# A fused bias and Gelu on ScalarE, per chunk, in place of a batched Gelu

## The chip, the cores and the metric

The kernel runs on one core of one Trainium2 chip. A core has TensorE (PE in the profile, with PEld for its weight loads), VectorE (DVE), ScalarE (ACT), GpSimd (POOL) and SyncE (SP). Each engine takes its own instructions in program order, and they are tied together by semaphores alone. The metric is the device time of one execution in microseconds; the kernel before took 2791.91 us, the median of three runs (2785.12 to 2800.44).

## The reference, cut to what matters

The model is attention, then six layers of local attention each followed by a feed-forward part, then a second attention and a mixture of experts. The input is 4 sequences of 512 tokens with 128 features. The change is in the feed-forward part of the six layers, which is computed for each of the 24 pairs of layer and sequence:

```python
def ffn_layer(x, g, bln, W1, b1, W2, b2):
    mu = x.mean(-1, keepdims=True)
    var = ((x - mu) ** 2).mean(-1, keepdims=True)
    xn = (x - mu) / jnp.sqrt(var + 1e-05) * g + bln
    hg = xn @ W1 + b1
    a, gate = jnp.split(hg, 2, -1)
    return a * jax.nn.gelu(gate, approximate=False) @ W2 + b2
```

W1 has 682 columns, so `a` and `gate` have 341 features each. They are kept transposed, features on partitions, in three chunks of 128, 128 and 85 (`FCH`), by 512 tokens.

## The kernel before

The layer stage is a software pipeline written out by hand. One iteration `it` (0 to 23) is one layer of one sequence; it has four slots (`i` = 0 to 3), one per tile of 128 tokens, and `T = 4 * it + i` counts tiles. All five engines have their own function `slot` for the same slot, and the order in it is the order of the work; the loop is `layer_slots`. In the slot of tile T, the scores and the softmax of T are made, the query and key rows of T+1 are rotated and normalised (VectorE and GpSimd), the projection of T+2 is made, and the probabilities of T-1 weigh the values.

The feed-forward part of iteration `it - 2` is laid into slots 0, 1 and 2 of iteration `it`. All of its matrix products use the one PSUM bank 7, one after another, so that each product waits until the one before it has been read out:

- slot 0: TensorE makes gate chunk 0 (`gate`, line L958) late in the slot. ScalarE moves it with its bias to the tile `gates` (`gate(it - 2, 0)`, L1323), and then copies the next iteration's shifted tokens (`shifted`, L1256 and L1257).
- slot 1: ScalarE evicts the transposed keys and queries of this tile (L1284, L1288) and makes two small steps of an inverse root (`guess`, L1276 and L1279). Then it moves gate chunk 1 and gate chunk 2 (L1323). TensorE makes chunk 1 ahead of the mixing product L929, and chunk 2 behind it, once chunk 1 has been moved (semaphore `f_g`); the scores of the tile (L888, L898) and the projections (L855) stand behind chunk 2 on its queue. ScalarE then runs `gelus`: the activation table that holds Gelu is loaded, two Gelus are done in place on `gates` (128x1024 and 85x512, L1329 and L1330), and the table `natural_log_exp_and_others` is loaded again (L1331). Behind them stand the exponentials of this tile's softmax (L1292) and the evictions of the projections (L1262).
- slots 1 and 2: TensorE makes the three plain chunks (L966), VectorE multiplies each with its gate (`hidden`, L1646), and waits for the Gelus by the semaphore `f_ge`.

This is so in the 22 iterations 2 to 23. The parts of the last two iterations (22 and 23) come after the loop, one after the other, with no attention work around them.

An automatic pass puts an activation table load ahead of an activation whose function is not in the table that is loaded at that point; Exp, Ln, Square, Copy and Identity need none in this kernel while `natural_log_exp_and_others` is loaded.

Of the kernel before, what the change touches and what calls it, by code (L numbers as in the profile page):

```python
# [17 lines left out]
ACT = mybir.ActivationFunctionType  # L18
# [30 lines left out]
FCH = [(0, 128), (128, 128), (256, FF - 256)]  # L49
# [29 lines left out]
def build(nc, I, out):  # L79
    with ExitStack() as ctx:  # L80
        def sb(name, shape, dt=F32):
            return ctx.enter_context(nc.sbuf_tensor(name, shape, dt))

        def sem(name):
            return ctx.enter_context(nc.semaphore(name))

        bank = ctx.enter_context(nc.psum_tensor("bank", [P, 8, 512], F32))
# [29 lines left out]
        bias = sb("bias", [P, 16])  # L117
# [7 lines left out]
        lb = sb("lb", [P, 10])  # L125
# [27 lines left out]
        gates = sb("gates", [P, 3, SEQ])  # L153
# [51 lines left out]
        def projections(a, b):  # L205
# [40 lines left out]
            sem(n) for n in ("l_s", "l_mx", "l_e", "l_p", "l_dn", "l_rd", "l_pn", "l_pt"))  # L246
        l_xt, l_xe, l_px, l_pc, l_mm, l_mw, l_m, l_res, l_xf, l_fn = (
            sem(n) for n in ("l_xt", "l_xe", "l_px", "l_pc", "l_mm", "l_mw", "l_m", "l_res", "l_xf", "l_fn"))
        f_h, f_g, f_ge, f_hd, f_y = sem("f_h"), sem("f_g"), sem("f_ge"), sem("f_hd"), sem("f_y")

        m_lg, m_sh, m_ex, m_oh, m_cum, m_ch, m_idx = (
            sem(n) for n in ("m_lg", "m_sh", "m_ex", "m_oh", "m_cum", "m_ch", "m_idx"))
# [6 lines left out]
        LAST = DEPTH * BATCH - 1  # L259
# [28 lines left out]
        def settle(eng):  # L288

            eng.sem_inc(settled, 1)  # L290
# [18 lines left out]
        def ln_squares(act, k):  # L309
            act.wait_ge(ln_c, k + 1)  # L310
            act.activation(sqn[:, :], xc[:, :], ACT.Square).then_inc(ln_sq, 1)
# [824 lines left out]
        def _(act):  # L1136
# [117 lines left out]
            def shifted(it, b):  # L1254

                act.activation(xs[0:64, b % 2, WIN:], zT[0:64, b, :], ACT.Copy).then_inc(l_xs, 1)  # L1256
                act.activation(xs[64:P, b % 2, WIN + 1:], zT[64:P, b, 0:SEQ - 1], ACT.Copy).then_inc(l_xs, 1)  # L1257

            def take(T, i, half):

                act.wait_ge(l_qk, 2 * T + half + 1)
                act.activation(raws(i)[:, half * INNER:(half + 1) * INNER],  # L1262
                               bank[:, 2 - 2 * half:4 - 2 * half, :].rearrange("p a t -> p (a t)"), ACT.Copy).then_inc(l_raw, 1)

            def squares(T, i):
                act.wait_ge(l_raw, 2 * T + 2)
                if not (isinstance(T, int) and T == 0):
                    act.wait_ge(l_ss, T)
                settle(act)
                act.activation(sq, raws(i), ACT.Square).then_inc(l_sq, 1)  # L1270

            def guess(T, i):

                act.wait_ge(l_ss, T + 1)
                settle(act)
                act.activation(small[:, 4, :], small[:, 0, :], ACT.Ln, scale=-2.0).then_inc(l_ln, 1)  # L1276
                act.wait_ge(l_ln, T + 1)
                settle(act)
                act.activation(nrm(i), small[:, 4, :], ACT.Exp, scale=-0.5).then_inc(l_gs, 1)  # L1279

            def keys(T, i):
                act.wait_ge(l_tk, T + 1)
                settle(act)
                act.activation(kw[:, i % 2, :, WIN:], bank[:, 0:2, :].rearrange("p a (c t) -> p (a c) t", t=P), ACT.Copy).then_inc(l_kd, 1)  # L1284

            def queries(T, i):
                act.wait_ge(l_tq, T + 1)
                act.activation(qT[:, i % 2, :, :], bank[:, 2:4, :].rearrange("p a (c t) -> p (a c) t", t=P), ACT.Copy).then_inc(l_qe, 1)  # L1288

            def exponentials(T, i):  # L1290
                act.wait_ge(l_e, T + 1)
                act.activation(probs(i), probs(i), ACT.Exp, scale=8.0).then_inc(l_p, 1)  # L1292

            def weighed(T, it, i, half):

                if half == 0 and i % 2 == 0 and not (isinstance(it, int) and it == 0):
                    act.wait_ge(l_m, 2 * it - 1 + i // 2)
                act.wait_ge(l_px, 2 * T + half + 1)
                settle(act)
                t = (i % 2) * P + half * 64  # L1300
                act.activation(pxs[:, i // 2, :, :, t:t + 64].rearrange("p c r (w t) -> p w (c r) t", w=2),  # L1301
                               bank[:, 4 - 2 * half:6 - 2 * half, :].rearrange("p w (h t) -> p w h t", t=WIN), ACT.Copy).then_inc(l_pc, 1)

            def windows(T, i):
                act.wait_ge(l_xt, T + 1)
                act.activation(xnat[:, i % 2, :, :], bank[:, 4, 0:2 * P].rearrange("p (w d) -> p w d", d=P), ACT.Copy).then_inc(l_xe, 1)

            def shift_ffn(j, b):
                act.wait_ge(l_res, j + 1)
                if not (isinstance(j, int) and j == 0):  # L1310
                    act.wait_ge(f_hd, 3 * j)
                settle(act)
                act.activation(xf[0:64, :], zT[0:64, b, :], ACT.Copy).then_inc(l_xf, 1)
                act.activation(xf[64:P, 1:], zT[64:P, b, 0:SEQ - 1], ACT.Copy).then_inc(l_xf, 1)

            def layer_root(j):
                act.wait_ge(ln_var, LAYER0 + j + 1)
                ln_inverse_root(act, LAYER0 + j, rstd_l, bank[:, 7, :])

            def gate(j, n):  # L1320
                m = FCH[n][1]
                act.wait_ge(f_h, 6 * j + n + 1)
                act.activation(gates[0:m, n, :], bank[0:m, 7, :], ACT.Identity, bias=lb[0:m, 6 + n:7 + n]).then_inc(f_g, 1)  # L1323

            def gelus(j):

                act.wait_ge(f_g, 3 * j + 3)
                settle(act)
                act.activation(gates[:, 0:2, :], gates[:, 0:2, :], ACT.Gelu).then_inc(f_ge, 1)  # L1329
                act.activation(gates[0:FCH[2][1], 2, :], gates[0:FCH[2][1], 2, :], ACT.Gelu).then_inc(f_ge, 1)  # L1330
                act.preload_act_table_set("natural_log_exp_and_others")  # L1331

            def mixed_weights(l, half):
                act.wait_ge(l_mm, 2 * l + half + 1)
# [3 lines left out]
            def slot(it, l, b, i, ahead):  # L1338

                T = it * TILES + i  # L1340
                first, second = isinstance(it, int) and it == 0, isinstance(it, int) and it == 1
                feeds = not (first or second)
                keys(T, i)
                queries(T, i)
                if ahead >= 1:
                    guess(T + 1, (i + 1) % 2)
                if i == 3 and not first:
                    shift_ffn(it - 1, (b - 1) % BATCH)
                if i == 1 and feeds:
                    gate(it - 2, 1)  # L1350
                    gate(it - 2, 2)
                    gelus(it - 2)
                exponentials(T, i)
                if ahead >= 2:
                    take(T + 2, i % 2, 0)
                    take(T + 2, i % 2, 1)
                if i == 3 and not first:
                    ln_squares(act, LAYER0 + it - 1)
                if ahead >= 2:
                    squares(T + 2, i % 2)  # L1360
                if not (first and i == 0):
                    for half in range(2):
                        weighed(T - 1, it if i else it - 1, (i - 1) % TILES, half)
                windows(T, i)
                if i == 3 and not first:
                    layer_root(it - 1)
                if i == 0 and feeds:
                    gate(it - 2, 0)
                if i == 0 and not (isinstance(it, int) and it == LAST):
                    if first or second or (isinstance(it, int) and it == 2):  # L1370
                        act.wait_ge(step_done, LAYER0 + 1)
                    else:
                        act.wait_ge(step_done, LAYER0 + it - 1)
                    act.wait_ge(l_xt, 4 * it) if not first else None
                    settle(act)
                    shifted(it + 1, (b + 1) % BATCH)
                if b == 0 and i >= 2:
                    mixed_weights(l, i - 2)
# [13 lines left out]
                weighed(N - 1, LAST, TILES - 1, half)  # L1392
            for n in range(3):
                gate(LAST - 1, n)
            gelus(LAST - 1)
            shift_ffn(LAST, BATCH - 1)
            ln_squares(act, LAYER0 + LAST)
            layer_root(LAST)
            for n in range(3):
                gate(LAST, n)  # L1400
            gelus(LAST)
            attention(1)
            norm_all_scalar(act, MOE0)
            act.wait_ge(m_tk, 1)
# [20 lines left out]
        def _(dve):  # L1425
# [216 lines left out]
            def hidden(j, n):  # L1642
                m = FCH[n][1]
                dve.wait_ge(f_h, 6 * j + n + 4)
                dve.wait_ge(f_ge, 2 * j + (1, 1, 2)[n])
                dve.scalar_tensor_tensor(out=hT[0:m, n, :], in0=bank[0:m, 7, :], scalar=lb[0:m, 3 + n:4 + n],  # L1646
                                         in1=gates[0:m, n, :], op0=ALU.add, op1=ALU.mult).then_inc(f_hd, 1)

# [218 lines left out]
```

## Time and profile before

| what | value |
|---|---|
| median of three runs | 2791.91 us (2785.12 to 2800.44) |
| the profiled execution | 2800.44 us, span 2798.6 us |
| busy share of the span | PE 79%, DVE 70%, ACT 54%, POOL 53% |
| TensorE's mean granted clock | 0.898 of full |
| instructions on ACT at L1323, L1329, L1330, L1331 | 72; 24 loads and 24 Gelus; 24; 24 loads |

The profiled execution's own time is 1.84 us above its span, and it was the slowest of the three runs. The layer stage takes the middle of the span: the first activation of L1329 starts at 586.3 us and the last at 2201.3 us. Two of its starts that follow each other are some 73 us apart (949.07 and 1023.04 us). Busy shares are averages over three stages with other limits, so the rows below are taken from the layer stage alone.

### The profile page before, as it was taken

What the parts mean: (1) busy time and instruction counts of PE and PEld (TensorE: products, weight loads), DVE (VectorE), ACT (ScalarE), POOL (GpSimd) and SP (SyncE); (2) the same over time, 40 slices, a digit from 0 to 9 for tenths busy, and PEclk for the clock granted to TensorE, in tenths of its full rate; (3) what the DMA queues carried; (4) which work ended last, traced back from release to release, by engine and by line L of the source; (5) the groups of instructions that cost most, each with busy time, mean ns of one, the idle gap of its engine ahead of it and who ended that gap; (6) DMA issues with size and microseconds to landing.
All of it is one profiled execution on the core that took longest, in us unless ns stands there. A gap on an engine that the chain in (4) does not pass through costs nothing.

```text
span 2798.6 us, 53907 instructions
## 1 busy us (share of the span) xinstructions
PE 2209.3 (79%) x21780; PEld 1179.8 (42%) x21780; DVE 1968.2 (70%) x2087; ACT 1508.8 (54%) x1863; POOL 1491.8 (53%) x1031
## 2 busy tenths in 40 slices
PE   4678867898898899888989898889898656787253
PEld 1111124555555555555555555555555211112253
DVE  2666628889888888888888888888886256762101
ACT  2255554666666666666666666666665313556000
POOL 5500017877776777777767767777774152000202
PEclk7688887999999999999999999999999757989586
DMA  4100000000000000100010001000000020000122
GB/s 153 51 18 24 13 1 2 16 2 17 2 10 18 17 2 2 26 17 1 2 26 3 16 2 26 2 17 2 9 2 2 4 79 13 24 24 16 51 70 67
DMA packets 55828, 59.08 MB, mean 21 GB/s; under 512 B 13142, under 2 KB 45012, under 8 KB 55508
## 3 DMA queue, kind: packets, MB, share of 16 engines
q1 hardware_dynamic: 53444, 50.77, 6.0%
q0 software_dynamic: 2128, 4.72, 0.7%
q8 instruction: 182, 2.98, 0.4%
q14 instruction: 74, 0.61, 0.1%
HBM read 44.07 MB, written 11.01 MB: 20 GB/s over the span
## 4 chain that ended last, share of the span: by engine, by line
PE 36%; POOL 18%; issue 18%; DVE 16%; ACT 8%; DMA 2%; SPq 1%; POOLq 0%; ACTq 0%; DVEq 0%
PE bank L731 5%; PE bank L702 4%; PE bank L855 4%; PE bank L919 4%; DVE big L1459 4%; POOL big L576 3%; POOL big L593 3%; PE bank L929 3%; POOL big L577 3%; POOL small L586 3%; DVE big L1565 2%; ACT big L1176 2%; ACT pxs L1301 2%; PE bank L898 1%; DVE small L1559 1%
## 5 line engine op out<-in xcount | busy, mean ns | idle before, releaser
L1459 DVE TENSOR_REDUCE big<-bank 128x1 f32<-128x512 f32 x512 | 328.5, 685 | 208.9 <-PE bank L702 204.3
L598 POOL TENSOR_TENSOR sc<-sc,small 128x1024 f32<-128x1024 f32 x96 | 263.4, 2744 | 366.6 <-DVE small L1601 366.6
L855 PE MATMUL bank<-wqk,xs 128*128 128x512 f32 x768 | 361.5, 613 | 13.0 <-ACT xs L1257 8.3
L929 PE MATMUL bank<-pxs,mw 128*128 128x256 f32 x1536 | 365.6, 381 | 0.0
L1292 ACT ACTIVATE sc<-sc 128x1024 f32<-128x1024 f32 x96 | 101.5, 1057 | 465.4 <-DVE sc L1591 465.3
L929 PEld LDWEIGHTS bank<-pxs,mw 128*128 128x128 f32 x1536 | 290.5, 192 | 101.2 <-issue 70.6
L1176 ACT ACTIVATE big<-bank 128x1024 f32<-128x1024 f32 x256 | 250.1, 1026 | 140.8 <-PE bank L716 138.4
L1565 DVE TENSOR_TENSOR big<-big,rotCl 128x2048 f32<-128x2048 f32 x96 | 226.4, 2358 | 79.3 <-POOL big L577 79.3
L702 PE MATMUL bank<-pxs 48*128 48x512 bf16 x512 | 189.2, 456 | 114.3 <-DVE big L1459 71.4
L1559 DVE TENSOR_REDUCE small<-big 128x32 f32<-128x2048 f32 x96 | 219.0, 2281 | 40.5 <-ACT big L1270 31.1
L1580 DVE TENSOR_TENSOR big<-big,small 128x1024 f32<-128x1024 f32 x192 | 245.1, 1277 | 1.1 <-POOL small L588 1.1
L919 PE MATMUL bank<-sc,xnat 32*128 32x512 f32 x1536 | 204.8, 648 | 43.6 <-ACT big L1262 40.9
L576 POOL TENSOR_TENSOR big<-big,rotSl 128x1024 f32<-128x1024 f32 x96 | 227.6, 2370 | 9.1 <-ACT big L1262 9.0
L577 POOL TENSOR_TENSOR big<-big,rotSl 128x1024 f32<-128x1024 f32 x96 | 227.5, 2370 | 0.0
L593 POOL TENSOR_TENSOR big<-big 128x1024 f32<-128x1024 f32 x96 | 226.3, 2358 | 0.0
L855 PEld LDWEIGHTS bank<-wqk,xs 128*128 128x128 f32 x768 | 140.3, 192 | 165.5 <-issue 157.3
L1301 ACT ACTIVATE pxs<-bank 128x1024 f32<-128x1024 f32 x192 | 185.6, 1019 | 25.9 <-PE bank L919 22.5
L702 PEld LDWEIGHTS bank<-pxs 48*128 48x128 bf16 x512 | 40.8, 95 | 363.5 <-DVE big L1459 265.8
L1270 ACT ACTIVATE big<-big 128x2048 f32<-128x2048 f32 x96 | 183.3, 1910 | 11.5 <-DVE small L1560 1.1
L1262 ACT ACTIVATE big<-bank 128x1024 f32<-128x1024 f32 x192 | 184.7, 1011 | 5.9 <-PE bank L855 5.9
L716 PE MATMUL bank<-pxs 56*128 56x512 bf16 x512 | 122.9, 425 | 57.0 <-DMA pxs<-big 31.8
L898 PE MATMUL bank<-kbuf,qT 64*32 64x64 f32 x12288 | 145.8, 226 | 17.3 <-issue 13.8
(236 smaller groups left out, 4012.8 us busy)
## 6 DMA issues: line engine op xcount, KB each, us to landing
wqk<-in_L_ffn_w SPq DMA_DIRECT2D x32, 256.0 KB, 3.1
wqk<-in_L_ffn_Wqkv SPq DMA_DIRECT2D x12, 512.0 KB, 4.4
pxs<-part_rows SPq DMA_DIRECT2D x64, 96.0 KB
pxs<-part_rows SPq DMA_DIRECT2D x64, 64.0 KB
wvt<-in_wv_layers_t SPq DMA_DIRECT2D x6, 512.0 KB, 4.6
wol<-in_L_ffn_Wo SPq DMA_DIRECT2D x6, 512.0 KB, 5.7
part_rows<-big SPq DMA_DIRECT2D x24, 128.0 KB
part_rows<-sc SPq DMA_DIRECT2D x24, 128.0 KB
```

The costliest lines, as they stand in the source:

```text
L576: pool.tensor_tensor(r4[:, :, :, 0:h], q4[:, :, :, h:], tab[:, :, :, 0:h], ALU.mult).then_inc(l_rb, 1)
L577: pool.tensor_tensor(r4[:, :, :, h:], q4[:, :, :, 0:h], tab[:, :, :, h:], ALU.mult).then_inc(l_rb, 1)
L593: pool.tensor_tensor(raws(i)[:, INNER:], raws(i)[:, INNER:], rotB[:, INNER:], ALU.add).then_inc(l_ak, 1)
L598: pool.tensor_tensor(p3, p3, rden(i).unsqueeze(2).broadcast_to([P, LH, 64]), ALU.mult).then_inc(l_pn, 1)
L702: pe.matmul(bank[:, 4 + r, :], qst[64 * r:64 * r + MAX_ROW, b % 2, p, qt * P:(qt + 1) * P], kst[64 * r:64 * r + MAX_ROW, b % 2, p, :], sta ...
L855: m = pe.matmul(bank[:, 2 - 2 * half + c, :], xs[:, b % 2, WIN + i * P:WIN + (i + 1) * P], wqk[:, (2 * half + c) * 512:(2 * half + c + 1) ...
L919: m = pe.matmul(bank[:, (4, 5, 2, 3)[w], :], xnat[32 * w:32 * w + 32, i % 2, half, :], p4[32 * w:32 * w + 32, :, half, :], start=(half == ...
L929: m = pe.matmul(bank[:, 6, part * 2 * P:(part + 1) * 2 * P], mw[:, 2 * (a % 4) + s, a // 4, :], pxs[:, part, a, s, :], start=(a == 0 and s ...
L1176: act.activation(pT[:, u % 2, 2 * half:2 * half + 2, :], bank[:, q:q + 2, :], ACT.Exp).then_inc(a_p, 1)
L1459: dve.tensor_reduce(nm[:, qt, 2 * p + r:2 * p + r + 1], bank[:, 4 + r, :], AX.X, ALU.max, negate=True).then_inc(a_mx, 1)
L1559: ch.link(dve.tensor_reduce(ss, sq.rearrange("p (h d) -> p h d", d=LD), AX.X, ALU.add))
L1565: dve.tensor_tensor(r4, r4, rotCl[:, i % TILES, :].rearrange("p (a d) -> p a d", a=2).unsqueeze(2).broadcast_to([P, 2, LH, LD]), ALU.mult) ...
```

## The change

The move of a gate chunk out of PSUM becomes the Gelu itself: ScalarE computes Gelu(x + bias) from bank 7 to `gates` in one instruction. The batched `gelus` is gone with its semaphore `f_ge`, and VectorE's `hidden` waits for the chunk's own gate by `f_g`. The table `natural_log_exp_and_others` is asked for again after chunk 0 in slot 0 and after chunk 2 in slot 1, and once after the three chunks of each of the last two parts.

```diff
-                act.activation(gates[0:m, n, :], bank[0:m, 7, :], ACT.Identity, bias=lb[0:m, 6 + n:7 + n]).then_inc(f_g, 1)
-
-            def gelus(j):
-
-                act.wait_ge(f_g, 3 * j + 3)
-                settle(act)
-                act.activation(gates[:, 0:2, :], gates[:, 0:2, :], ACT.Gelu).then_inc(f_ge, 1)
-                act.activation(gates[0:FCH[2][1], 2, :], gates[0:FCH[2][1], 2, :], ACT.Gelu).then_inc(f_ge, 1)
-                act.preload_act_table_set("natural_log_exp_and_others")
+                act.activation(gates[0:m, n, :], bank[0:m, 7, :], ACT.Gelu, bias=lb[0:m, 6 + n:7 + n]).then_inc(f_g, 1)
...
                 if i == 1 and feeds:
                     gate(it - 2, 1)
                     gate(it - 2, 2)
-                    gelus(it - 2)
+                    act.preload_act_table_set("natural_log_exp_and_others")
                 exponentials(T, i)
...
                 if i == 0 and feeds:
                     gate(it - 2, 0)
+                    act.preload_act_table_set("natural_log_exp_and_others")
...
             for n in range(3):
                 gate(LAST - 1, n)
-            gelus(LAST - 1)
+            act.preload_act_table_set("natural_log_exp_and_others")
...
             for n in range(3):
                 gate(LAST, n)
-            gelus(LAST)
+            act.preload_act_table_set("natural_log_exp_and_others")
...
                 dve.wait_ge(f_h, 6 * j + n + 4)
-                dve.wait_ge(f_ge, 2 * j + (1, 1, 2)[n])
+                dve.wait_ge(f_g, 3 * j + n + 1)
```

On ScalarE's queue, at the end of slot 0 and in slot 1 of an iteration inside the loop (`kbuf` and `qT` are the keys and queries of the tile, `small` the inverse root, `sc` the exponentials; the lines of the changed kernel stand behind a +):

```order
 L1306 ACTIVATE xnat<-bank 128x256 [waits l_xt]
 L1322 ISA
-L1323 ACTIVATE gates<-bank,lb 128x512 [waits f_h]
+L1323 ACT_TABLE_LOAD
+L1323 ACTIVATE gates<-bank,lb 128x512 [waits f_h]
+L1361 ACT_TABLE_LOAD
 L1256 ACTIVATE xs<-zT 64x512 [waits step_done,l_xt]
```

Chunk 0 now has a table load on each side. Neither of the two waits for a semaphore.

A little later on the same queue, in slot 1, from the second step of the inverse root to the exponentials:

```order
 L1279 ACTIVATE small<-small 128x32 [waits l_ln]
 L1322 REGISTER_ALU
+L1323 ACT_TABLE_LOAD
 L1323 ACTIVATE gates<-bank,lb 128x512 [waits f_h]
 L1322 REGISTER_ALU
 L1323 ACTIVATE gates<-bank,lb 85x512 [waits f_h]
-L1327 REGISTER_ALU
-L1329 ACT_TABLE_LOAD [waits f_g]
-L1329 ACTIVATE gates<-gates 128x1024
-L1330 ACTIVATE gates<-gates 85x512
-L1331 ACT_TABLE_LOAD
+L1344 ACT_TABLE_LOAD
```

Two activations are gone, and the load that stood behind chunks 1 and 2 stands ahead of them. After the loop, each of the last two parts looks like this on ScalarE:

```order
+L1323 ACT_TABLE_LOAD
 L1323 ACTIVATE gates<-bank,lb 128x512 [waits f_h] x2
 L1323 ACTIVATE gates<-bank,lb 85x512 [waits f_h]
-L1329 ACT_TABLE_LOAD [waits f_g]
-L1329 ACTIVATE gates<-gates 128x1024
-L1330 ACTIVATE gates<-gates 85x512
-L1331 ACT_TABLE_LOAD
+L1388 ACT_TABLE_LOAD
```

There the count of loads stays at two. TensorE's queue is the same in both kernels, and VectorE's too but for the semaphore that `hidden` waits for.

## Rows read from the trace of the kernel before

**Rows 1.** Busy time by window, the loop; columns named in the row ahead.
```profile
core 0: us, PE busy (x) PEld busy (x) DVE busy (x) ACT busy (x) POOL busy (x), PEclk, DMA share, GB/s
570.00:2150.00 1580.00, 1410.23 (x16992) 856.43 (x16994) 1379.04 (x1145) 1030.07 (x1266) 1171.27 (x755) 0.98 0.04 10
```

**Rows 2.** Waits in the loop, 570 to 2150: total us, times, longest.
```profile
PEld bank L958 <- ACT gates L1323: 34.6, 22, 1.7
...
ACT gates L1323 <- PE bank L958: 26.0, 22, 1.2
```

**Rows 3.** Chain that ended last, near 1020: start, us, what.
```profile
1018.87 1.03 ACT qT L1288
...
1020.42 0.67 ACT gates L1323
...
1021.13 1.09 PE bank L958 x2
```

**Rows 4.** Timeline of ACT, 1016 to 1028: start, us, engine, line, what, [idle before].
```profile
1016.09 0.68 ACT L1323 ACTIVATE gates<-bank,lb 128x512 f32<-128x512 f32 x1
1016.66 0.62 ACT L1256 ACTIVATE xs<-zT 64x512 f32<-64x512 f32 x1
...
1020.27 0.23 ACT L1279 ACTIVATE small<-small 128x32 f32<-128x32 f32 x1
1020.41 0.67 ACT L1323 ACTIVATE gates<-bank,lb 128x512 f32<-128x512 f32 x1
1022.26 0.68 ACT L1323 ACTIVATE gates<-bank,lb 85x512 f32<-85x512 f32 x1 [1.18 <-PE bank L958]
1023.04 1.28 ACT L1329 ACT_TABLE_LOAD   x1
1024.34 1.06 ACT L1329 ACTIVATE gates<-gates 128x1024 f32<-128x1024 f32 x1
...
1025.93 1.28 ACT L1331 ACT_TABLE_LOAD   x1
1027.22 1.06 ACT L1292 ACTIVATE sc<-sc 128x1024 f32<-128x1024 f32 x1
```

**Rows 5.** Groups of ACT by line in the loop: count, busy us, mean ns.
```profile
L1329 ACT ACT_TABLE_LOAD x22 | 28.2, 1283 | 2.5 <-ACT gates L1323 0.4
...
L1329 ACT ACTIVATE gates<-gates 128x1024 f32<-128x1024 f32 x22 | 23.3, 1057 | 0.2
...
L1330 ACT ACTIVATE gates<-gates 85x512 f32<-85x512 f32 x22 | 13.5, 613 | 0.0
```

**Rows 6.** Timeline of PE, the same slot.
```profile
1021.13 1.09 PE L958 MATMUL bank<-xc,w 128*85 128x512 f32 x2 [0.97 <-ACT gates L1323]
...
1022.58 1.49 PE L898 MATMUL bank<-kbuf,qT 64*32 64x64 f32 x128
```

**Rows 7.** Timeline of DVE, the same slot and its end.
```profile
1024.40 1.22 DVE L1586 TENSOR_REDUCE small<-bank 128x16 f32<-128x1024 f32 x1
1025.79 1.22 DVE L1591 TENSOR_TENSOR sc<-bank,small 128x1024 f32<-128x1024 f32 x1 [0.18 <-DVE small L1586]
...
1033.31 0.75 DVE L1646 SCALAR_TENSOR_TENSOR hT<-bank,lb,gates 128x512 f32<-128x512 f32 x1 [1.38 <-PE bank L966]
```

**Rows 8.** Timeline of PE behind four of its longer idle times.
```profile
643.72 2.00 PE L919 MATMUL bank<-sc,xnat 32*128 32x512 f32 x16 [1.97 <-ACT big L1262]
...
679.70 2.85 PE L972 MATMUL bank<-hT,w 128*128 128x512 f32 x6 [2.91 <-DVE hT L1646]
...
1302.39 3.69 PE L919 MATMUL bank<-sc,xnat 32*128 32x512 f32 x16 [2.29 <-ACT big L1262]
...
1847.87 4.54 PE L972 MATMUL bank<-hT,w 128*128 128x512 f32 x6 [2.86 <-DVE hT L1646]
```

**Rows 9.** Timelines of ACT, DVE and PE after the loop.
```profile
2164.09 0.69 ACT L1323 ACTIVATE gates<-bank,lb 128x512 f32<-128x512 f32 x1 [2.49 <-PE bank L958]
...
2171.82 0.75 DVE L1646 SCALAR_TENSOR_TENSOR hT<-bank,lb,gates 128x512 f32<-128x512 f32 x1 [14.69 <-ACT gates L1329]
...
2169.32 1.12 PE L966 MATMUL bank<-xc,w 128*128 128x512 f32 x2 [0.77 <-ACT gates L1323]
```

More of the change, by code:

```diff
@@ L248, in build @@
             sem(n) for n in ("l_xt", "l_xe", "l_px", "l_pc", "l_mm", "l_mw", "l_m", "l_res", "l_xf", "l_fn"))
-        f_h, f_g, f_ge, f_hd, f_y = sem("f_h"), sem("f_g"), sem("f_ge"), sem("f_hd"), sem("f_y")
+        f_h, f_g, f_hd, f_y = sem("f_h"), sem("f_g"), sem("f_hd"), sem("f_y")
         m_lg, m_sh, m_ex, m_oh, m_cum, m_ch, m_idx = (
```

## The prediction, made before the changed kernel was run

> **What bounds the kernel now.** I read the windows first. In the loop TensorE is busy 1410 of 1580 us (89%) and VectorE 1379 (87%), while ScalarE has 1030 (65%) [rows 1]. By shares alone ScalarE has room, and two Gelus off it or two table loads onto it would be worth nothing. So I read next who waits for whom, to see whether there is one place where that is false. There is one: TensorE's weight load for the third gate chunk waits for ScalarE's eviction of the second, 22 times in 22 iterations, 34.6 us in all [rows 2]. The chain of waits says the same around 1020 us: the eviction of the queries, then ScalarE's gate eviction, then TensorE's L958 [rows 3]. It takes this way in 14 of the 22 iterations, of which the one shown is the first whole one behind 1000 us; in the others it passes by GpSimd and VectorE, which arrive almost together with it, as shown below. ScalarE's timeline shows why: from the move of chunk 0 at 1016.09 to chunk 1 at 1020.41 it never idles [rows 4]. The only ScalarE waits for a gate product in the loop are 22 of about 1.18 us, all ahead of chunk 2 [rows 2, 4]. Chunks 0 and 1 never wait: their products have long been ready.
>
> **What the change removes.** Two Gelus per iteration, 1.06 and 0.61 us [rows 5]. They run from 1024.34 to 1025.93, with a load behind them to 1027.21, and the exponentials start at 1027.22 [rows 4]. But what these need is VectorE's subtraction, which ends at 1025.79 + 1.22 = 1027.01 [rows 7]. So the Gelus and both loads lie beside VectorE's softmax, and taking them away gains at most 0.2 us there. I count that gain at nothing, since the softmax itself will be later. The fused Gelu costs what the eviction did: a Gelu and an exponential of the same size both take 1.06 us [rows 4], so I give the function no price. Bounded by the longest row of 0.68 us against a Gelu of 85x512 in 0.61 us, it is 0.1 us either way.
>
> **What it adds, step by step.** Loads go from two to four in each of 22 iterations, and three of the four stand ahead of chunk 1's move: one before chunk 0, one behind it, one before chunk 1. The trace has loads at this size, 1.28 us each [rows 5]. Price of one: from the end of a gate move at 1022.94 to the next activation at 1024.34 is 1.40 us; from the start of the other load to the exponentials it is 1.29 us. An added load also takes away the overlap of two neighbouring activations, which is 0.1 us (1016.09 + 0.68 against 1016.66) [rows 4]. So it costs 1.39 to 1.50 us, and I take 1.43. Could the wait of the activation behind it hide it? Not where the product is ready already, which is the case for chunks 0 and 1. Three make 4.3 us (4.2 to 4.5).
>
> The Trainium skill, "ScalarE: Activation LUTs", section "What ACT_TABLE_LOAD costs", has a load of 1.283 us and a drain of 1.38 us, 2.66 us for each switch, and under "Table sets: the hidden batching unit" it says to batch calls by set. This trace agrees with the load to the nanosecond, but not with the drain: from one activation's end to the next one's start there are 1.40 us. By the page the three would cost 8.0 us instead of 4.3.
>
> What is queued behind: on ScalarE the token copies, the key and query evictions (which the scores need) and the inverse root; on TensorE, behind chunk 2's product, the scores, the projections of T+2 and the whole rest of the slot. The gap ahead of chunk 2's product was 0.97 us, ended by chunk 1's move [rows 6]; chunk 2's product now comes 4.3 us later, and the gap grows to 5.3 us, less the part by which chunk 1's own product is held by chunk 0's move (its load ahead, at most 1.4 us): about 4 to 5 us. The scores ended at 1022.58 + 1.49 = 1024.07 [rows 6] and VectorE's maximum started at 1024.40 [rows 7], so VectorE feels 4.3 - 0.3 = 4.0 us. Later in the slot it again waits 1.38 us for TensorE's plain chunk [rows 7], which is late by the full 4.3. I take 4.1 us per iteration, on all engines at once. The next slots have nothing that doesn't follow from this one, and TensorE and VectorE are both near 90% busy, so I see no place where it is given back. Where a chain goes by GpSimd instead, GpSimd starts from VectorE's softmax and from ScalarE's inverse root (3.0 us late), so it is delayed as well.
>
> **A second cost: the clock.** After some idle times TensorE's next matmuls run at the lower level, 1.2 GHz. Sixteen weighing matmuls take 2.00 us after 1.97 us of idle but 3.69 after 2.29; six output matmuls take 2.85 after one idle time of 2.91 us but 4.54 after another of 2.86 [rows 8]. So a slow stretch costs 1.7 us, and idle times of two to three microseconds bring it sometimes. The mean granted clock of 0.98 in the loop [rows 1] shows that they are rare. The new idle time of 4 to 5 us is longer than any of these, in every iteration. I take 0.9 of 1.7, about 1.6 us per iteration, paid by chunk 2's product and the scores on the same path. Its bounds are 0 (no more slow stretches than before) and 3.4 (two each time).
>
> **After the loop.** The load ahead of chunk 0 lies in an idle time of 2.49 us, and VectorE's first product no longer waits for the Gelus, at 2171.82, but for TensorE's L966, which ends at 2170.44 [rows 9]: 1.4 us less. The last part has the same shape with a slower TensorE, and at most as much to win. Together I take 2 us off.
>
> **The sum.** 22 x (4.1 + 1.6) = 125, less 2, is +123 us. On the profiled execution that is 2800.4 + 123 = 2924 us. That execution was 8.5 us above the median of the three runs, so for the median I forecast 2791.9 + 123 = 2915 us, 4.4% slower.
>
> **The rivals.**
> - *No more slow stretches.* For it: 2.91 us of idle without one [rows 8]. Against: 1302 and 1847 us. Then 22 x 4.1 - 2 = +88, 2880 us.
> - *Given back later.* Some slack in slots 2, 3 and 0 that the rows hide takes up the delay, and only ScalarE's own surplus counts: two loads more, 2.9, less the Gelus' 1.67, is 1.2 us per iteration, with 22 iterations +26, less 2: 2816 us. For it: ScalarE's 35% idle [rows 1]. Against: it is TensorE that is late, at 89%.
> - *Two slow stretches, or new waits behind them.* 22 x (4.1 + 3.4) - 2 = +163, 2955 us.
> - *A drain with each switch.* If a load ahead of a PSUM read costs an extra that the present rows don't have, as large again as the load, three of them add 3.9 us: 22 x (4.1 + 3.9 + 1.6) - 2 = +209, 3001 us. Against: 1.40 and 1.29 us at the two loads that the trace has [rows 4]. The Trainium skill's "ScalarE: Activation LUTs" ("What ACT_TABLE_LOAD costs") has such a drain.
> - *The other side: loads under the wait.* A load that waits for nothing can run while ScalarE waits for its gate product. If ScalarE comes to chunk 0 and chunk 1 early, all three hide, and the Gelus' 1.67 us becomes a gain where the exponentials are bound by ScalarE: 22 x 1.67 + 2 = 39 us less, 2753 us. It decides from the point where ScalarE idles 1.4 us ahead of those two moves. After the loop it does so (2.49 us, rows 9); in the loop it has no idle time there at all [rows 2, 4].
>
> **How the numbers follow.** Chances: the forecast 0.50; no more slow stretches 0.22; given back 0.13; two stretches 0.08; the drain 0.02; the other side 0.05. The range 2860 to 2950 holds the forecast, the first rival and the lower half of the third, with the bounds of the load's price (22 x 0.3 = 7 us) and of the runs' own spread: about 0.78. Half a percent (14 us) is about what a measurement of this kernel can tell. Slower by more than that: all but the other side and a little of "given back", 0.92; within it 0.03; faster 0.05.
>
> **What would show it.** Right: 92 loads instead of 48, no idle time between chunk 0's and chunk 1's moves, TensorE's gap ahead of L958 (85 columns) at 4 to 5 us 22 times, iterations of 78 to 79 us instead of 73, a mean clock in the loop near 0.96. Wrong: a gap of 4 us with iterations of 74 us (given back), a load that takes more than 1.5 us from activation to activation, or idle time of ScalarE ahead of chunk 1.

## The result, and the profile after

The changed kernel takes 2903.66 us (median of four runs, 2890.9 to 2912.65), the kernel before beside it 2790.23 us: a ratio of 1.040, 95% interval 1.035 to 1.045. It is slower by 113 us. The forecast was 2915 us with a range of 2860 to 2950, so time and direction came out as forecast; the two terms of the sum did not come out exactly, and the experiments below show by how much each was off. The profiled execution took 2895.91 us (span 2894.1 us), 7.8 us under the median of its kernel, where that of before lay above its own. So the difference of the two profiles (95.5 us) is less than that of the medians, and I count by iterations.

The page's busy times, after:

```profile
PE 2220.3 (77%) x21684; PEld 1186.8 (41%) x21780; DVE 1948.6 (67%) x2087; ACT 1536.6 (53%) x1859; POOL 1470.0 (51%) x1031
```

ScalarE is busy 28 us more than the 1508.8 before and has a lower share all the same, since the span grew by more. The loop by window as in [rows 1], with an end 95 us later since the loop is longer, and the table loads among ScalarE's groups by line:

```profile
570.00:2245.00 1675.00, 1428.61 (x16852) 862.26 (x16938) 1346.66 (x1134) 1049.68 (x1254) 1142.67 (x752) 0.95 0.03 9
L1323 ACT ACT_TABLE_LOAD x46 | 59.0, 1283 | 0.8
L1361 ACT ACT_TABLE_LOAD x22 | 28.2, 1283 | 0.4
L1344 ACT ACT_TABLE_LOAD x22 | 28.2, 1283 | 0.4
```

With one each after the last two parts that makes 92 loads, against 48. The mean granted clock in the loop went from 0.98 to 0.95. Now the timeline of ScalarE in one iteration, end of slot 0 and slot 1, which answers to [rows 4]:

```profile
1030.14 0.38 ACT L1306 ACTIVATE xnat<-bank 128x256 f32<-128x256 f32 x1
1030.54 1.28 ACT L1323 ACT_TABLE_LOAD   x1
1031.84 0.69 ACT L1323 ACTIVATE gates<-bank,lb 128x512 f32<-128x512 f32 x1
1032.54 1.28 ACT L1361 ACT_TABLE_LOAD   x1
1033.84 0.63 ACT L1256 ACTIVATE xs<-zT 64x512 f32<-64x512 f32 x1
...
1037.70 1.28 ACT L1323 ACT_TABLE_LOAD   x1
1038.99 0.69 ACT L1323 ACTIVATE gates<-bank,lb 128x512 f32<-128x512 f32 x1
1041.78 0.68 ACT L1323 ACTIVATE gates<-bank,lb 85x512 f32<-85x512 f32 x1 [2.09 <-PE bank L958]
1042.48 1.28 ACT L1344 ACT_TABLE_LOAD   x1
1047.28 1.06 ACT L1292 ACTIVATE sc<-sc 128x1024 f32<-128x1024 f32 x1 [3.52 <-DVE sc L1584]
```

Three things are to be seen. No idle time stands ahead of the moves of chunks 0 and 1, so no load is hidden. From chunk 0's start to chunk 1's it is 7.15 us, against 4.32 in [rows 4]: 2.83 us for two loads, 1.42 each. And ScalarE then idles 3.52 us ahead of the exponentials, waiting for VectorE: the time won by dropping the Gelus is spent on waiting. The fused Gelu takes 0.69 and 0.68 us, as the Identity did.

TensorE in the same slot, in the first and the last of 21 iterations, and at chunk 1's product in one of them, which answers to [rows 6]. The last line is the window of chunk 2's product at 1039.73, with the columns of [rows 1]:

```profile
575.10 2.00 PE L958 MATMUL bank<-xc,w 128*85 128x512 f32 x2 [4.30 <-ACT gates L1323]
...
643.68 1.12 PE L958 MATMUL bank<-xc,w 128*128 128x512 f32 x2 [1.00 <-ACT gates L1323]
...
1039.73 2.00 PE L958 MATMUL bank<-xc,w 128*85 128x512 f32 x2 [4.30 <-ACT gates L1323]
...
1042.52 2.06 PE L898 MATMUL bank<-kbuf,qT 64*32 64x64 f32 x128
...
2131.48 2.00 PE L958 MATMUL bank<-xc,w 128*85 128x512 f32 x2 [4.30 <-ACT gates L1323]
```
```profile
1039.73:1041.73 2.00, 2.00 (x2) 0.66 (x4) 0.00 (x0) 0.00 (x0) 1.92 (x3) 0.50 0.00 0
```

The gap ahead of chunk 2's product is 4.30 us, where it was 0.97 to 1.28, and the product behind it takes 2.00 us instead of 1.09, the scores 2.06 instead of 1.49. The granted clock is 0.50 during that product, the lower level of 1.2 GHz, where it was 1.00 during the one at 1021.13 in [rows 6]. The 4.30 us are not the delay: the gap grew by 3.0 us, and chunk 1's product has a new wait of 1.00 us for the move of chunk 0. From chunk 0's product to chunk 2's of the same iteration it is 12.20 us (638.64 to 650.84), against 7.91 before (645.64 to 653.55), so the three loads delay chunk 2 by 4.29 us. The same two ends in the kernel before:

```profile
583.06 1.09 PE L958 MATMUL bank<-xc,w 128*85 128x512 f32 x2 [1.28 <-ACT gates L1323]
...
2039.70 1.09 PE L958 MATMUL bank<-xc,w 128*85 128x512 f32 x2 [1.28 <-ACT gates L1323]
```

Both pairs span 20 iterations: 1556.38 us after, 1456.64 us before, or 77.82 and 72.83 us each. 4.99 us times 22 iterations is 110 us of the 113.

The last view shows where VectorE felt it. Its maximum over the scores by line, before and after, with the idle time ahead of it at the end of the row:

```profile
L1586 DVE TENSOR_REDUCE small<-bank 128x16 f32<-128x1024 f32 x96 | 116.8, 1217 | 30.6 <-PE bank L898 30.6
```
```profile
L1579 DVE TENSOR_REDUCE small<-bank 128x16 f32<-128x1024 f32 x96 | 116.9, 1218 | 142.5 <-PE bank L898 142.5
```

The wait for the scores grew by 112 us, 5.1 us per iteration, in this one group.

### The profile page after: what moved, and what is told of

Same layout as the page of the kernel before. It is cut to its first block, busy times and chain, and to the rows that moved or that the text cites. A ratio compares the mean times of both kernels' runs of the same rounds, so it can differ in the third digit from the quotient of the medians.

```text
span 2894.1 us, 53763 instructions
## 1 busy us (share of the span) xinstructions
PE 2220.3 (77%) x21684; PEld 1186.8 (41%) x21780; DVE 1948.6 (67%) x2087; ACT 1536.6 (53%) x1859; POOL 1470.0 (51%) x1031
## 4 chain that ended last, share of the span: by engine, by line
PE 47%; issue 13%; ACT 13%; POOL 12%; DVE 11%; DMA 2%; SPq 1%; POOLq 0%; ACTq 0%; DVEq 0%
PE bank L855 7%; PE bank L929 6%; PE bank L919 5%; PE bank L731 5%; PE bank L702 4%; DVE big L1452 3%; PE bank L898 3%; ACT pxs L1301 2%; POOL big L576 2%; POOL big L593 2%; ACT L1323 2%; PE bank L958 2%; POOL big L577 2%; ACT big L1176 2%; PE bank L966 2%
## 5 line engine op out<-in xcount | busy, mean ns | idle before, releaser
L1573 DVE TENSOR_TENSOR big<-big,small 128x1024 f32<-128x1024 f32 x192 | 241.0, 1256 | 1.1 <-POOL small L588 1.1
L1579 DVE TENSOR_REDUCE small<-bank 128x16 f32<-128x1024 f32 x96 | 116.9, 1218 | 142.5 <-PE bank L898 142.5
L1301 ACT ACTIVATE pxs<-bank 128x1024 f32<-128x1024 f32 x192 | 185.7, 1020 | 39.9 <-PE bank L919 36.5
L958 PE MATMUL bank<-xc,w 128*128 128x512 f32 x144 | 102.4, 800 | 119.4 <-ACT gates L1323 116.5
```

What stands on the lines that cost most here:

```text
L1573: dve.tensor_tensor(r3, r3, nrm(i)[:, half * LH:(half + 1) * LH].unsqueeze(2).broadcast_to([P, LH, LD]), ALU.mult).then_inc((l_yq, l_yk)[h ...
```

## The experiments

All are compared with the kernel before on the same chip. Iteration means are taken from the starts of chunk 2's product, 20 intervals each, in one profiled execution.

| kernel | median us | ratio to before (95%) | gap ahead of chunk 2, median us | iteration, us |
|---|---|---|---|---|
| the change | 2903.7 | 1.0398 (1.0347 to 1.0450) | 4.30 | 77.82 |
| e1, loads alone in these places | 2900.0 | 1.0386 (1.0336 to 1.0436) | 4.30 | 77.84 |
| e2, two chunks fused, one load ahead | 2818.5 | 1.0100 (1.0071 to 1.0130) | 2.70 | 74.07 |
| e3, two loads more, in idle time | 2790.1 | 0.9993 (0.9970 to 1.0016) | 1.28 | 72.66 |
| e4, the change with the gap filled | 2871.6 | 1.0286 (1.0227 to 1.0345) | 0.86 | 76.65 |
| e5, copies moved | 2802.2 | 1.0036 (1.0017 to 1.0056) | 0 | 72.99 |
| e6, copies moved, chunk 1 early | 2795.4 | 1.0023 (0.9998 to 1.0047) | 0 | 72.80 |
| e7, all fused, two loads | 2802.4 | 1.0029 (1.0008 to 1.0050) | 0, with 1.0 ahead of chunk 1 | 73.20 |
| e8, before with an idle time filled | 2800.2 | 1.0032 (1.0012 to 1.0052) | 1.28 | 73.02 |

### e1: the loads without the fusion

```diff
 # on the kernel before
                 if i == 1 and feeds:
+                    act.preload_act_table_set("gelu_and_others")
                     gate(it - 2, 1)
...
                 if i == 0 and feeds:
+                    act.preload_act_table_set("gelu_and_others")
                     gate(it - 2, 0)
+                    act.preload_act_table_set("natural_log_exp_and_others")
```

> The kernel before, with its Identity moves and its batched Gelus, but with the table loads where the change has them: one on each side of chunk 0, one ahead of chunk 1 (and the one behind the Gelus as before), four per iteration in 22 iterations. Theory (the place of three loads ahead of chunk 1 makes the time, the fusion itself nothing): TensorE's gap ahead of L958 (85 columns) 4.3 us as in the changed kernel, iterations near 78 us, +100 to +115 us over before. The Gelus' 1.67 us stay behind chunk 2, where VectorE's softmax (1.1 us later than ScalarE) hides most of it. Rival (the fused Gelu out of PSUM, or the wait of each product for f_g, makes the time): near the kernel before, within 20 us.

Measured: 2900.04 us, 109 us over before and as slow as the change, whose interval it shares. TensorE's waits for the gates between 570 and 2150 us (of both chunks, total, times, longest):

```profile
PEld bank L958 <- ACT gates L1323: 123.8, 42, 4.7
PE bank L958 <- ACT gates L1323: 110.3, 42, 4.3
```

The loads in their new places make the whole loss with no Gelu fused. The rival falls: neither the PSUM read by a Gelu nor the wait for `f_g` costs anything that shows. It also shows what the Gelus had been worth: e1 still runs them (1.67 us per iteration) and is not slower than the change without them.

### e2: one load ahead of chunk 1

```diff
 # on the changed kernel
-                act.activation(gates[0:m, n, :], bank[0:m, 7, :], ACT.Gelu, bias=...).then_inc(f_g, 1)
+                act.activation(gates[0:m, n, :], bank[0:m, 7, :], ACT.Gelu if n else ACT.Identity, bias=...).then_inc(f_g, 1)
...
                     gate(it - 2, 2)
+                    gelu_first(it - 2)
...
                     gate(it - 2, 0)
-                    act.preload_act_table_set("natural_log_exp_and_others")
```

> The changed kernel, but chunk 0 is moved by Identity as before and gets its Gelu in place in slot 1, behind chunk 2. Two loads per iteration as before, of which one stands ahead of chunk 1. Theory: one added load on the path, gap 1.0 to 1.3 us plus 1.43, so 2.4 to 2.7 us; 22 x 1.4 = +31 us, and with some slow stretches behind the gap up to +45. Rival (the number of loads counts, not their place): 0. Rival (the delay is taken up by slack later in the iteration as long as it is small): under +10.

Measured: 2818.51 us, +28 us. TensorE's waits in the loop:

```profile
PEld bank L958 <- ACT gates L1323: 66.6, 22, 3.1
PE bank L958 <- ACT gates L1323: 57.7, 22, 2.7
```

One load ahead of chunk 1, with the count at two as before, makes the gap 2.7 us and costs 1.24 us per iteration, 27 us over 22. So it is not the number of loads, and a small delay is not swallowed either. The 27 us are not the load's alone. Chunk 2's product took over 1.5 us in only 3 of 22 iterations, but the scores right behind it were longer in 12 of the 22, where none were in the kernel before:

```profile
656.79 2.06 PE L898 MATMUL bank<-kbuf,qT 64*32 64x64 f32 x128
```

The two groups together are some 9 us longer over the loop than in the kernel before; how much of that arrives, no run here separates.

### e3: as many loads, in ScalarE's idle time

```diff
 # on the kernel before
+                if i == 2 and feeds:
+                    act.preload_act_table_set("gelu_and_others")
+                    act.preload_act_table_set("natural_log_exp_and_others")
                 exponentials(T, i)
```

> The kernel before with two more table loads per iteration, both in slot 2 ahead of the exponentials, where ScalarE idles about 7 us. Four loads per iteration, as in the change. Theory (place): 0, within 6 us. Rival (each load costs wherever it stands, by a drain or a stall of others): 22 x 2.8 = +60 us.

Measured: 2790.11 us, ratio 0.9993 (0.9970 to 1.0016): nothing. ScalarE's timeline at the place:

```profile
1041.40 1.28 ACT L1354 ACT_TABLE_LOAD   x1
1042.69 1.28 ACT L1355 ACT_TABLE_LOAD   x1
1048.49 1.06 ACT L1292 ACTIVATE sc<-sc 128x1024 f32<-128x1024 f32 x1 [4.52 <-DVE sc L1594]
```

The two loads stand back to back in the idle time, 0.01 us apart, and 4.52 us of it are left. 92 loads cost nothing here and 113 us in the change.

### e4: the gap filled

```diff
 # on the changed kernel, TensorE's slot, ahead of chunk 2's product
+                if i == 1 and not (first or second):
+                    pe.wait_ge(l_xe, T)
+                    for _ in range(16):
+                        pe.matmul(bank[:, 5, :], maskw[:, 1, :], maskr[:, :], start=True, stop=True)
```

> The changed kernel, and TensorE runs 16 mask matmuls into PSUM bank 5 (which nothing reads before it is written anew) in its gap ahead of chunk 2. They take some 3.5 us and end before chunk 1 has been moved, so they are on no path; all that they change is that TensorE is busy there. Theory (the gap brings a slow stretch of TensorE behind it, worth 0.8 us net per iteration): chunk 2's product 1.09 us instead of 2.00, the scores 1.49 instead of 2.06, and 15 to 25 us less than the changed kernel. Rival (slow stretches cost nothing net, all 5.0 us per iteration are the loads'): the changed kernel's time. Rival (the clock is given by what went before in a longer past): products slow all the same.

Measured: 2871.63 us, 32 us under the change. TensorE's timeline in the slot:

```profile
1038.27 3.40 PE L1025 MATMUL bank<-maskr,maskw 128*128 128x512 bf16 x15
1042.53 1.09 PE L958 MATMUL bank<-xc,w 128*85 128x512 f32 x2 [0.86 <-ACT gates L1327]
...
1043.98 1.48 PE L898 MATMUL bank<-kbuf,qT 64*32 64x64 f32 x128
```

More work makes it faster: with TensorE busy in the gap, chunk 2's product takes 1.09 us and the scores 1.48 us. In the change 19 of the 22 products took over 1.5 us and all 22 groups of scores took longer than before, in e4 none of either. The mean granted clock in the loop is 0.98 again, as in [rows 1]. The difference splits the loss in two: the clock's part is 77.82 - 76.65 = 1.17 us per iteration by the profiles (26 us) and 32 us by the medians; the loads' own part is 76.65 - 72.83 = 3.82 us (84 us) and 81 us by the medians.

### e5 and e6: less in front of chunk 1

```diff
 # e5, on the kernel before: the block of shifted(it + 1, ...) moved
                 queries(T, i)
+                if i == 2 and not (isinstance(it, int) and it == LAST):
+                    ...
+                    shifted(it + 1, (b + 1) % BATCH)
...
-                if i == 0 and not (isinstance(it, int) and it == LAST):
-                    ...
-                    shifted(it + 1, (b + 1) % BATCH)
 # e6, on e5
                 queries(T, i)
+                if i == 1 and feeds:
+                    gate(it - 2, 1)
...
                 if i == 1 and feeds:
-                    gate(it - 2, 1)
                     gate(it - 2, 2)
```

> The kernel before, with the two copies of shifted tokens (1.27 us) moved from the end of slot 0 to slot 2, behind the queries, where ScalarE idles. Chunk 1's move, the keys and the queries come 1.3 us earlier. It asks whether what delays in full also gains in full. Theory (VectorE and GpSimd arrive almost together with ScalarE, with 0.3 to 0.6 us to spare): TensorE's gap ahead of chunk 2 goes from 1.28 us to near 0.3, but VectorE's softmax starts no earlier, so 0 to -8 us. Rival (TensorE alone bounds, a gain there counts in full): 22 x 1.0 = -22 us.

> The kernel before, with the copies moved as in e5, and the move of chunk 1 ahead of the two steps of the inverse root (0.6 us). Theory: the gap ahead of chunk 2 is gone, the rest as in e5: 0 to -10 us. Rival (TensorE alone bounds): 22 x 1.28 = -28 us. A small cost is possible: the inverse root comes 0.6 us later than in e5, and GpSimd waits for it.

Measured: 2802.23 us (+12 us) and 2795.37 us (+5 us, with 1.0 just inside the interval). The gap that opened this case is gone, and nothing is won. TensorE's waits in e5's loop, and two of VectorE's groups there:

```profile
PEld bank L958 <- ACT gates L1323: 8.4, 17, 0.8
PE bank L958 <- ACT gates L1323: 2.6, 8, 0.4
L1560 DVE TENSOR_SCALAR small<-small 128x32 f32<-128x32 f32 x96 | 125.0, 1302 | 3.3
L1580 DVE TENSOR_TENSOR big<-big,small 128x1024 f32<-128x1024 f32 x192 | 249.5, 1300 | 1.1 <-POOL small L588 1.1
```

The two groups took 1191 and 1277 ns a piece before; 11 and 4 us more in all. So VectorE was as late as ScalarE, and coming earlier to it helps nobody. A longer L1560 is no added work: it ends with a product of GpSimd's however early it began (last section), so its length tells how long VectorE waited there. That these longer operations are the 12 us is argued from the sums, not shown; e6 has them also (1260 and 1295 ns) and costs less.

### e7: the fusion without its loads in front

```diff
 # on the changed kernel, with the copies moved as in e5
                 queries(T, i)
+                if i == 1 and feeds:
+                    gate(it - 2, 1)
+                    gate(it - 2, 2)
+                    act.preload_act_table_set("natural_log_exp_and_others")
                 if ahead >= 1:
                     guess(T + 1, (i + 1) % 2)
...
                     gate(it - 2, 0)
-                    act.preload_act_table_set("natural_log_exp_and_others")
```

> All three chunks fused as in the change, but with two loads per iteration: the Gelu table is loaded ahead of chunk 0 and stays until chunk 2 has been moved; the steps of the inverse root, which need the other table, go behind it, and the copies are moved as in e5. Ahead of chunk 1 stand one load more (+1.43), the copies less (-1.27) and the inverse root less (-0.6). Theory (what stands ahead of chunk 1 makes the time, the fusion nothing): the gap ahead of chunk 2 is under 1.3 us; the inverse root is done 4 us later, so GpSimd's small steps and the VectorE product that needs them come up to 1.5 us later than before; between -5 and +30 us over before, against the change's +113. Rival (the fusion costs): +80 us or more.

Measured: 2802.44 us, +12 us, where the change with the same fused Gelus has +113. The wait that took the place is GpSimd's for the inverse root:

```profile
L585 POOL TENSOR_TENSOR small<-small 128x32 f32<-128x32 f32 x96 | 80.0, 833 | 127.2 <-ACT small L1279 127.1
```

It was 46.0 us before. The VectorE product behind it is longer (1361 ns a piece at the line that was L1580, against 1277). The nearest comparison is e5, which has the same moved copies and the batched Gelus: 2802.23 us. So the fusion can be had free, but it wins nothing either: the Gelus it takes away had been hidden.

### e8: the same filler in the kernel before

```diff
 # on the kernel before, TensorE's slot, ahead of the weighing product
+                if i == 0 and not (first or second):
+                    pe.wait_ge(ln_r, LAYER0 + it - 1)
+                    for _ in range(9):
+                        pe.matmul(bank[:, 7, :], maskw[:, 1, :], maskr[:, :], start=True, stop=True)
```

> The kernel before, and in slot 0 TensorE runs 9 mask matmuls (2.0 us) into PSUM bank 7, which is free there, in its idle time of 1.97 to 2.3 us ahead of the weighing product. In the profile of before, 9 of some 22 of these idle times are followed by a slow product. Theory from e4 (filling an idle time takes away the slow stretch behind it): these nine go, 9 x 1.7 = 15 us at most; as VectorE and GpSimd are as late as TensorE, half of it or less comes through: 0 to -12 us. Rival (in a kernel with short idle times the slow stretches move elsewhere): 0.

Measured: 2800.22 us, +9 us, outside what was expected. The expectation miscounted: of the 22 such products of before, 12 stand behind idle times of 1.96 to 2.29 us, and 8 of these took over 2.3 us; the other ten had no idle time ahead of them. In e8 none of the 22 is slow. The same product in the same iteration before and in e8:

```profile
936.66 3.27 PE L919 MATMUL bank<-sc,xnat 32*128 32x512 f32 x16 [1.98 <-ACT big L1262]
```
```profile
936.79 1.89 PE L1036 MATMUL bank<-maskr,maskw 128*128 128x512 bf16 x8
938.61 2.00 PE L919 MATMUL bank<-sc,xnat 32*128 32x512 f32 x16
```

The slow products are gone, and the kernel is not faster. The filler takes nearly the whole idle time (1.89 of 1.98 us), and in ten iterations there was none for it to fill, so there it delays what follows. An estimate from the rows: the eight slow products had cost 9.5 us over their 2.00, and ten fillers in busy stretches add 18 us, which nets to +9. The sum fits, but slack on VectorE is left out of it, so it is argued and not shown. No version beats the kernel before.

## Why the prediction was right, and where its terms were off

- **The place.** Right. The waits of [rows 2] pointed at the one spot where ScalarE, 65% busy, holds TensorE. e1 and e3 show it from both sides: the same number of loads costs 109 us there, and nothing with the two added loads some 18 us behind chunk 1's move in the same iteration. The chain of [rows 3] passes chunk 1's move in 13 of the 22 iterations, not in 14 as the prediction has it; nothing hangs on that.
- **What the Gelus were worth.** Right: nothing. e1 keeps them and takes the change's time; ScalarE's 3.52 us of idle ahead of the exponentials show where their 1.67 us went.
- **The price of a load.** Right: 1.43 us taken, 1.42 us measured, and three delay chunk 2's product by 4.29 us, against 4.3 taken. The gap ahead of it is 4.30 us in 21 iterations and 2.86 in the last, which copies no tokens; that the 4.30 us nearly equal the delay is chance. The Trainium skill's drain of 1.38 us per switch ("ScalarE: Activation LUTs", "What ACT_TABLE_LOAD costs") doesn't appear: from one activation's end to the next one's start there are 1.32 us (1030.52 to 1031.84), and e3's two loads start 1.29 us apart. By the Trainium skill's 2.66 us in that section chunk 2's product would have come 8.0 us later, an estimate from its figure. The rival made from it falls. The Trainium skill's rule to batch by set ("ScalarE: Activation LUTs", "Table sets: the hidden batching unit") agrees with e7, which has two loads per iteration and costs 12 us; but e3 has four and costs nothing, so in this kernel the place decides.
- **How much of the delay arrives.** Too high: 4.1 us of 4.3 per iteration were taken, 3.8 arrive (e4), 6 us over all. The step named nothing that could become shorter. In e4 VectorE's wait for the scores is 124.5 us against 30.6 before, so 4.3 us per iteration do reach it, and some 10 us over the loop come back elsewhere. VectorE's group L1560 went from 1191 to 1055 ns a piece in e4 and its product L1580 from 1277 to 1256, 17 us in all. That these are what comes back fits in sign and is larger than needed; it is argued, not shown.
- **The clock.** Right in kind, too high in size: 1.6 us per iteration were taken (0.9 x 1.7 is 1.53), 1.2 to 1.45 are shown by e4. The size of a slow stretch was read from longer groups of matmuls; here the product and the scores lose 0.91 + 0.57 = 1.48 us where both are slow throughout, and 27 us over the 22 iterations, 1.25 each. That is close to what e4 gives back, so nearly all of it arrives.
- **After the loop.** Right: the first product of VectorE there waits no longer for a Gelu but for TensorE, in both parts. In the first the wait is 13.38 us against 14.69, in the second 10.65 against 11.04, so 1.7 us were won of the 2 forecast:

```profile
2266.11 0.75 DVE L1639 SCALAR_TENSOR_TENSOR hT<-bank,lb,gates 128x512 f32<-128x512 f32 x1 [13.38 <-PE bank L966]
```

- **The sum.** +123 forecast, +113 measured. The two terms give 5.7 us per iteration and were 4.99: 0.7 x 22 = 16 us too many in the loop by the profiles; the medians are 10 us apart, within the runs' spread.
- **The rivals.** "No more slow stretches" lay nearest (2880 us) and falls by e4. "Given back" falls by the iterations of 77.8 us, and so does "two slow stretches", which needed 80.3 (72.8 + 7.5). "Loads under the wait" falls in the loop, where nothing idles ahead of chunks 0 and 1; after the loop the loads do hide.

## What to carry to other kernels

Before adding a short operation to an engine with idle time, look for the places where another engine waits for it: the same 1.4 us load is free in one slot and costs 1.2 us or more in the next. Two chains that arrive together make such a place one-sided, since a delay on one counts almost in full and a gain on it counts for nothing (e5, e6). And where a new wait leaves TensorE idle for some microseconds, price the slower matmuls behind it as well: here they were about a quarter of the loss.

## What the runs showed of the hardware

TensorE's clock: behind idle times of 4.30 us the next product was slow in 19 of 21 iterations, with a granted clock of 0.50 (1.2 GHz) in the one shown. Behind 2.7 us (e2) it was slow in 3 of 22, but the scores after it were in 12, so one should look past the first product. Work thrown away kept the clock at the higher level of 2.4 GHz (e4): granted 1.00 during the product at 1042.53.

VectorE's small operation L1560 on 128x32 elements takes 0.18 to 2.16 us in the kernel before. VectorE, and then GpSimd, at two places each:

```profile
1016.56 1.89 DVE L1560 TENSOR_SCALAR small<-small 128x32 f32<-128x32 f32 x1
...
1052.96 0.49 DVE L1560 TENSOR_SCALAR small<-small 128x32 f32<-128x32 f32 x1
```
```profile
1016.05 2.36 POOL L576 TENSOR_TENSOR big<-big,rotSl 128x1024 f32<-128x1024 f32 x1
...
1051.06 2.35 POOL L576 TENSOR_TENSOR big<-big,rotSl 128x1024 f32<-128x1024 f32 x1
```

Both times it ends 0.04 us behind GpSimd's product (1018.45 and 1018.41; 1053.45 and 1053.41), however early it began, and the difference is 0.03 to 0.05 us in all 87 cases between 560 and 2300 us. The Trainium skill, "SBUF — State Buffer", section "Who interferes with whom", has the port pair that VectorE and GpSimd share as a lock held for the whole instruction, with `tensor_scalar` among the operations that can take it; this trace agrees. It would explain why moving ScalarE's copies changed VectorE's times in e5; no run here tests that by itself.
